# Rotary keys on VectorE in the product's own bank, without a fold product

### What is the reference?

```python
KVC, QC, R = (128, 192, 64)
def _rope(x, L):
    half = x.shape[-1] // 2
    ...
    x1, x2 = (x[..., :half], x[..., half:])
    return jnp.concatenate([x1 * cos - x2 * sin, x1 * sin + x2 * cos], axis=-1)
kv_c = kv @ W_kvc
...
k_rope = kv_c @ W_kr
q_rope = _rope(q_rope, lq)
k_rope = _rope(k_rope, lk)
scale = 1.0 / np.sqrt(HD + R).astype(np.float32)
scores = (jnp.einsum('bhqd,bkhd->bhqk', q_nope, k_nope) + jnp.einsum('bhqr,bkr->bhqk', q_rope, k_rope)) * scale
good = (k_ids <= qs) & (k_ids >= qs - LOOKBACK)
scores = jnp.where(good[:, None, :, :], scores, NEG)
attn = jax.nn.softmax(scores, axis=-1)
```

### What was edited?

The fold product and its matrix are gone. The key product comes first in the round, and the turned latent keys come between the two halves of the first quarter of an output product. VectorE multiplies rows 0 to 63 into `kp`, then rows 64 to 127 into rows 0 to 63 of the product's own PSUM bank, adds the two there, and copies the last column out; the table's last column is scaled by -0.5 once, ahead of the rounds. ScalarE writes the high half on rows 0 to 63 with the last column added, and copies it to rows 64 to 127; VectorE computes the low half from the bank and the last column. In VectorE's and ScalarE's order these stand ahead of the work on the first half of the turned probabilities.

```diff
@@ -391,8 +390,6 @@
                 pool.tensor_copy(identr[:], ident[:])
-                for i in range(2):
-                    pool.tensor_tensor(fold[:, i * R:(i + 1) * R], ident[:, 0:R], ident[:, R:P], ALU.add)
 
@@ -739,9 +736,8 @@
     kvt = sb("kvt", [P, 2, LK + 1], F32R)
     kv_last = sb("kv_last", [P, 4])
     kvr = sb("kvr", [P, 4, 2, KT, KVC], F32R)
-    kp = sb("kp", [P, LM])
-    kp_last = sb("kp_last", [P, 1])
-    kps = sb("kps", [P, LM])
+    kp = sb("kp", [R, LK])
+    kp_last = sb("kp_last", [R, 1])
     krot = sb("krot", [P, LM], F32R)
     krot_lo = sb("krot_lo", [P, LM], F32R)
     qn_l = e.stage[:, 2048:3072].rearrange("p (u n) -> p u n", u=2)
@@ -768,7 +764,7 @@
     qnh_s, qnl_s = sem("queries_high"), sem("queries_low")
     qrh_s, qrl_s = sem("rotary_queries_high"), sem("rotary_queries_low")
     kv_done, kvh_s, kvt_s = sem("kv_done"), sem("kvt_high"), sem("kvt_ready")
-    kr_done, kp_s, kps_s, fold_s = sem("kr_done"), sem("kp_rotated"), sem("kp_shifted"), sem("kp_folded")
+    kr_done, kp_s, kps_s, tk_s = sem("kr_done"), sem("kp_multiplied"), sem("kp_added"), sem("key_table_scaled")
     krh_s, krl_s = sem("rotary_keys_high"), sem("rotary_keys_low")
     kvr_done, kvr_cp = sem("kvr_done"), sem("kvr_copied")
     s_done = sem("scores_done")
@@ -925,12 +921,18 @@
 
                 def rotary_keys(n):
                     dve.wait_ge(kr_done, n + 1)
-                    dve.scalar_tensor_tensor(kp[:], KR[:, 0:LM], KR[:, LM:LK], tk[:, 0:LM], ALU.add, ALU.mult)
-                    dve.scalar_tensor_tensor(kp_last[:], KR[:, LM:LK], -1.0, tk[:, LM:LK], ALU.mult, ALU.mult).then_inc(kp_s, 1)
+                    dve.scalar_tensor_tensor(kp[:], KR[0:R, 0:LK], KR[0:R, LM:LK], tk[0:R, :], ALU.add, ALU.mult).then_inc(kp_s, 1)
+                    dve.wait_ge(kp_s, 3 * n + 1)
+                    dve.scalar_tensor_tensor(KR[0:R, 0:LK], KR[R:P, 0:LK], KR[R:P, LM:LK], tk[R:P, :], ALU.add, ALU.mult).then_inc(kp_s, 1)
+                    dve.wait_ge(kp_s, 3 * n + 2)
+                    dve.tensor_tensor(KR[0:R, 0:LK], KR[0:R, 0:LK], kp[:], ALU.add).then_inc(kp_s, 1)
+                    dve.wait_ge(kp_s, 3 * n + 3)
+                    dve.tensor_copy(kp_last[:], KR[0:R, LM:LK]).then_inc(kps_s, 1)
 
                 def rotary_keys_low(n):
-                    dve.wait_ge(krh_s, n + 1)
-                    dve.tensor_tensor(krot_lo[R:P, :], KR[R:P, 0:LM], krot[R:P, :].bitcast(F32), ALU.subtract).then_inc(krl_s, 1)
+                    dve.wait_ge(krh_s, 2 * n + 1)
+                    dve.scalar_tensor_tensor(krot_lo[R:P, :], KR[0:R, 0:LM], kp_last[:, 0:1], krot[0:R, :].bitcast(F32),
+                                             ALU.add, ALU.subtract).then_inc(krl_s, 1)
 
                 def probs_low(m, k):
                     dve.wait_ge((t0_cp, t1_cp)[k], m + 1)
@@ -995,15 +997,16 @@
                             out_low(n - 3, tile, (s // 4 + (0 if j == 3 else 1)) % 2, jb)
                         if j == 2 and not (isinstance(p, int) and t < 2):
                             residual(t - 2, s // 4, 16 * p)
+                        rotary_keys_low(n)
                         if two:
                             probs_low(n - 2, 0)
-                        rotary_keys_low(n)
-                        if two:
                             probs_low(n - 2, 1)
                         weight_sum(p, n, s)
                         masked_scores(n, u)
 
                 window_centres(0)
+                dve.tensor_scalar(tk[:, LM:LK], tk[:, LM:LK], -0.5, None, ALU.mult).then_inc(tk_s, 1)
+                dve.wait_ge(tk_s, 1)
                 dve.memset(krot_lo[0:R, :].bitcast(F32), 0.0)
                 pair(0)
                 with dve.Fori(1, PAIRS - 1) as p:
@@ -1058,13 +1061,12 @@
                     after(act, o_done, n - 3)
                     act.copy(kvr[:, j].rearrange("p a k c -> p (a k c)"), KVT).then_inc(kvr_cp, 1)
 
-                def shifted_keys(n):
-                    act.wait_ge(kp_s, n + 1)
-                    act.activation(kps[:], kp[:], ACT.Identity, bias=kp_last[:, 0:1]).then_inc(kps_s, 1)
-
                 def rotary_keys_high(n):
-                    act.wait_ge(fold_s, n + 1)
-                    act.copy(krot[:], KR[:, 0:LM]).then_inc(krh_s, 1)
+                    act.wait_ge(kps_s, n + 1)
+                    after(act, s_done, 2 * n)
+                    act.activation(krot[0:R, :], KR[0:R, 0:LM], ACT.Identity, bias=kp_last[:, 0:1]).then_inc(krh_s, 1)
+                    act.wait_ge(krh_s, 2 * n + 1)
+                    act.copy(krot[R:P, :], krot[0:R, :].bitcast(F32)).then_inc(krh_s, 1)
 
                 def copy_probs(m, k):
                     act.wait_ge((t0_done, t1_done)[k], m + 1)
@@ -1096,11 +1098,9 @@
                         if three:
                             out_high(n - 3, t if j == 3 else t - 1, (s // 4 + (0 if j == 3 else 1)) % 2, (j + 1) % 4)
                         copy_keys(n, j)
-                        shifted_keys(n)
+                        rotary_keys_high(n)
                         if two:
                             copy_probs(n - 2, 0)
-                        rotary_keys_high(n)
-                        if two:
                             copy_probs(n - 2, 1)
                         if more:
                             distance(n + 1, p + (s + 1) // 8, (s + 1) % 8)
@@ -1146,6 +1146,7 @@
 
                 def turn_keys(n):
                     after(pe, pt_lo, n - 2)
+                    pe.wait_ge(kvt_s, n + 1)
                     for i in range(2):
                         for k in range(KT):
                             m = (i * KT + k) * KVC
@@ -1160,10 +1161,6 @@
                     pe.wait_ge(qnl_s, n + 1)
                     after(pe, nb_s, n)
 
-                def fold_keys(n):
-                    pe.wait_ge(kps_s, n + 1)
-                    pe.matmul(KR[:, 0:LM], fold[:], kps[:], start=True, stop=True).then_inc(fold_s, 1)
-
                 def rotary_scores(u, g):
                     pe.matmul(S[:, g, :], qrt[:, u, g * P:(g + 1) * P], krot[:], start=False, stop=False)
                     return pe.matmul(S[:, g, :], qrt[:, u, g * P:(g + 1) * P], krot_lo[:], start=False, stop=True)
@@ -1171,6 +1168,7 @@
                 def rotary_scores_wait(n):
                     pe.wait_ge(qrl_s, n + 1)
                     pe.wait_ge(krl_s, n + 1)
+                    pe.wait_ge(krh_s, 2 * n + 2)
 
                 def turn_probs(m, u, keys):
                     pe.wait_ge(pr_s, m + 1)
@@ -1213,19 +1211,20 @@
                         two = not (isinstance(p, int) and n < 2)
                         one_tile = 1 - s // 4
                         two_tiles = s // 4
-                        if j == 3:
-                            if not (isinstance(p, int) and t < 1):
-                                out_product(t - 1, one_tile, FIRST[j], FIRST[j] + 2)
-                        elif not (isinstance(p, int) and t < 2):
-                            out_product(t - 2, two_tiles, FIRST[j], FIRST[j] + 2)
                         rotary_keys(n)
-                        turn_keys(n)
+                        for i in range(2):
+                            if j == 3:
+                                if not (isinstance(p, int) and t < 1):
+                                    out_product(t - 1, one_tile, FIRST[j] + i, FIRST[j] + i + 1)
+                            elif not (isinstance(p, int) and t < 2):
+                                out_product(t - 2, two_tiles, FIRST[j] + i, FIRST[j] + i + 1)
+                            if i == 0:
+                                turn_keys(n)
                         latent_scores_wait(n)
                         latent_scores(u, 0)
                         latent_scores(u, 2)
                         if two:
                             turn_probs(n - 2, u, n + 1)
-                        fold_keys(n)
                         if j >= 2:
                             if not (isinstance(p, int) and t < 1):
                                 out_product(t - 1, one_tile, SECOND[j], SECOND[j] + 2)
```

More of the change, by code:

```diff
@@ L207, in cross_attention @@
     identr = sb("identr", [P, P], F32R)
-    fold = sb("fold", [P, P])
     cx = sb("cx", [P, 2, DC * LK])
@@ L218, in cross_attention, with query_stage @@
     with ExitStack() as qctx:
-        query_stage(nc, qctx, e, qn_d, qr_d, ident, wvo, wkvc, wkr, tk, iota, seg_i, identr, fold, cx, cx_in, area, cxs, cxh_s, cxl_s, qn_out, qr_out,
+        query_stage(nc, qctx, e, qn_d, qr_d, ident, wvo, wkvc, wkr, tk, iota, seg_i, identr, cx, cx_in, area, cxs, cxh_s, cxl_s, qn_out, qr_out,
                     x, ctxT, seg, Wkvc, Wkr2, Wdq, WuqT, WukT, WuvT, Wo, Wqr, tab_k, tab_q, tab_i)
     with ExitStack() as kctx:
-        key_stage(nc, kctx, e, x_mid, qn_d, qr_d, ident, wsum, wvo, wkvc, wkr, tk, iota, seg_i, identr, fold, cx, cx_in, area, cxs, cxh_s, cxl_s, qn_out, qr_out,
```

(5 more changed lines are left out.)

### What did one profiled run look like?

One profiled execution on the slowest core, in us unless ns is written; L12 is line 12 of the kernel. 1 busy time (PEld: TensorE's weight loads), 2 busy tenths in 40 slices (PEclk: granted clock), 3 DMA queues, 4 the chain that ended last, 5 costly groups with the idle time before them and its releaser, 6 DMA issues. The chain is left out here.

```text
span 1315.5 us, 25288 instructions
## 1 busy us (share of the span) xinstructions
PE 1250.8 (95%) x8175; PEld 1006.5 (77%) x8194; DVE 935.6 (71%) x2520; ACT 810.6 (62%) x1691; POOL 779.8 (59%) x609
## 2 busy tenths in 40 slices
PE   6999958999999999999999999979999998899998
PEld 5777747899999999999999999767887886444444
DVE  6656646766666666666666666389999998788885
ACT  5633337877777777777777777245545555566665
POOL 5223348878777877877777778134455554344342
PEclk9999989999999999999999999989999999999999
DMA  7527775444444443443444444351211110000000
GB/s 263 201 97 248 232 237 167 139 143 138 134 130 141 142 136 126 147 142 125 142 140 137 130 138 139 104 209 51 72 48 48 48 48 1 9 24 24 21 19 32
DMA packets 109447, 153.76 MB, mean 117 GB/s; under 512 B 8912, under 2 KB 83024, under 8 KB 107344
## 3 DMA queue, kind: packets, MB, share of 16 engines
q1 hardware_dynamic: 109392, 153.05, 36.1%
HBM read 119.46 MB, written 33.55 MB: 116 GB/s over the span
## 5 line engine op out<-in xcount | busy, mean ns | idle before, releaser
L1203 PE MATMUL ps<-wvo,yt 128*128 128x512 f32 x768 | 209.3, 409 | 1.6 <-DVE yt L946 1.6
L878 POOL TENSOR_TENSOR stage<-stage,rinv 128x1024 f32<-128x1024 f32 x64 | 121.3, 1895 | 121.0 <-ACT stage L1054 113.6
L1203 PEld LDWEIGHTS ps<-wvo,yt 128*128 128x128 f32 x768 | 144.2, 188 | 34.5 <-DVE yt L946 2.0
L1046 ACT ACTIVATE stage<-stage,nb 128x257 f32<-128x257 f32 x256 | 127.5, 500 | 54.0 <-DVE nb L960 54.0
L1650 PE MATMUL s_ps<-self_wqkv,s_xnt 128*128 128x512 f32 x576 | 143.8, 404 | 3.1 <-ACT s_xnt L1564 1.8
L861 POOL TENSOR_TENSOR queries_or_context<-cx,queries_or_context 128x1028 fp32r<-128x1028 f32 x63 | 138.1, 2193 | 0.1
L1650 PEld LDWEIGHTS s_ps<-self_wqkv,s_xnt 128*128 128x128 f32 x576 | 107.2, 190 | 30.1 <-ACT self_wqkv L1621 1.8
L1157 PE MATMUL ps<-kvt,qn 128*128 128x256 f32 x768 | 128.4, 289 | 0.9 <-POOL qn L872 0.9
L937 DVE TENSOR_TENSOR pt<-ps,pt 128x512 fp32r<-128x512 f32 x128 | 88.3, 691 | 54.9 <-ACT pt L1073 52.9
L960 DVE CUSTOM_DVE_ANT_0 stage<-ps,stage 128x256 f32<-128x256 f32 x256 | 109.8, 480 | 8.8 <-issue 8.7
L1134 PE MATMUL ps<-queries_or_context,wkvc 128*128 128x258 f32 x768 | 104.3, 286 | 10.6 <-PEq L319 10.6
(11 more groups left out here) (226 smaller groups left out, 3174.0 us busy)
## 6 DMA issues: line engine op xcount, KB each, us to landing
cx<-in_ctxT SPq DMA_DIRECT2D x64, 514.0 KB, 4.2
qn_d<-stage SPq DMA_DIRECT2D x8, 2048.0 KB, 6.4
stage<-qn_d SPq DMA_DIRECT2D x128, 128.0 KB, 2.3
stage<-qr_d SPq DMA_DIRECT2D x128, 128.0 KB, 2.7
stage<-in_Wffn SPq DMA_DIRECT2D x64, 192.0 KB, 2.8
stage<-in_Wffn SPq DMA_DIRECT2D x16, 768.0 KB, 4.7
qr_d<-ln_buf SPq DMA_DIRECT2D x32, 256.0 KB, 4.6
ln_buf<-in_x SPq DMA_DIRECT2D x16, 256.0 KB, 6.0
```

The costliest lines, as they stand in the source:

```text
L878: pool.tensor_tensor(pr[:, u, :, 0:LM], pr[:, u, :, 0:LM], rinv[:, u, :].rearrange("p (a b) -> p a b", b=1).to_broadcast([P, 4, LM]), ALU. ...
L1046: last = act.activation(pr[:, u, g, :], pr[:, u, g, :], ACT.Exp, bias=nb[:, u, g:g + 1], scale=-1.0, accum_out=rsum[:, u, g:g + 1])
L1203: last = pe.matmul(CB, yt[:, ty, b, k, :], wvo[:, a, head(k), :], start=(k + i == 0), stop=(k == H - 1 and i == 2))
```

### How fast was the old version?

| what | number |
|---|---|
| median of three runs (lowest, highest) | 1320.27 us (1319.12 to 1321.63) |
| the profiled execution's own time, its span | 1317.35 us, 1315.5 us |
| busy share of the span | TensorE 95%, VectorE 71%, ScalarE 62%, GpSimd 59% |
| busy in the 100 us from 530 to 630 us | TensorE 100.00 us, VectorE 66.83 us, ScalarE 74.83 us, GpSimd 78.48 us |
| granted clock in that stretch | 1.00 |

### What did the forecast say?

The prediction took TensorE to set the pace: 0.25 (fold) + 0.19 (wait) - 0.07 (head cost) = 0.37 us a round, times 64 about 24 us, so 1320 - 24 = 1296 us, range 1288 to 1309 us.

### What happened to the run time?

Change in run time: -1.9%.

The kernel after takes 1294.18 us (median of four runs, 1293.35 to 1294.43), against 1319.69 us before in the same comparison: a ratio of 0.9814, with a 95% interval of 0.9802 to 0.9825. That is 25.5 us less. The profiled execution took 1293.35 us, its span was 1291.6 us.

What follows compares the result with a forecast made beforehand.

Steps and rivals of the forecast that it cites:

- TensorE sets the pace: In the stage of 64 rounds, TensorE runs with hardly a gap; VectorE is busy about two thirds, ScalarE about three quarters.
- the fold's time counts in full: In every round, removing the fold product saves TensorE 0.25 us, from its start to the second output product's start.
- the new work fits on VectorE: Three operations of about 0.49 us and a 0.15 us copy fill most of VectorE's 1.39 us wait for the key product.
- about 1 us: Forecast margin in each round by which the rotary keys' low half is ready before the rotary scores need it.
- the extra 0.19 us of the output product behind the fold: Second output product, 1.59 against 1.40 us: mostly a wait for the rotary keys' low half, which should go.
- the price of the fold: TensorE time per round credited to removing the fold product itself: 0.25 us, read from start to start.
- the sum: Net gain per round: 0.25 + 0.19 - 0.07 = 0.37 us, times 64 about 24 us.
- the fold alone would surely bring 16 us: The sure part over 64 rounds: the fold product's removal alone gives 16 us, so 1304 us.
- the earlier key product: Key product 1.4 us earlier in the round; with the chain over TensorE gone, the low-half wait should go.
- the key product at the head of the round would wait up to 0.08 us for the latent keys: New cost at the round's head: third key matmul needs the latent keys' low half; up to 0.08 us allowed.

### Why was the prediction right in its time and wrong in three of its steps?

The main cause: the fold product, in which TensorE added the swapped half of the rotary keys to the first in each of the 64 rounds, cost TensorE about 0.40 us in a steady round, and the change took it away together with the order that made the rotary keys ready only just in time. A product of the fold's kind put back at its old place in the changed kernel, with no one waiting for it, lengthened the steady rounds from 9.61 to 10.01 us and the kernel from 1294.18 to 1315.58 us: 21.4 of the 25.5 us.

**That TensorE sets the pace, that with earlier rotary keys the fold's time counts in full, and that the new work fits on VectorE: right.** Steady rounds went from 10.07 to 9.61 us. VectorE's four operations on the rotary keys took 1.64 us, and the keys' low half, the last part to be made, was ready 1.38 us before TensorE loaded weights for the rotary scores; in each fourth round, in which VectorE adds a residual first, 0.87 us before. The prediction had counted on about 1 us.

**That the extra 0.19 us of the output product behind the fold (1.59 us, the round's first output product 1.40 us) was mostly a wait for the rotary keys' low half: wrong, and with it the price of the fold.** With that wait taken out of the old kernel and the fold kept, the product was still 1.59 us long and the kernel took 1318.55 us against 1318.46. Without the fold the same product is 1.47 us, with a fold put back 1.56 us, and the turned probabilities ahead of it go from 0.79 to 0.87 us. So 0.25 us, read from the fold's start to the next start, was too little for the fold: part of its time lies in its neighbours' rows, and the whole is about 0.40 us. That the sum came out well was partly luck: 0.12 of the 0.19 us, and 0.08 us in the turned probabilities, were TensorE's own time that went away with the fold, though no one had waited in it. Two smaller misses also offset each other: the sum took 0.37 us in 64 rounds, 24 us, and it was 0.46 us in 57 rounds, 26 us.

The Trainium skill says in "FP8 and Floating Point Precision", section "TensorE Precision Notes", that a true fp32 product takes four passes through the array. At 2.4 GHz, the level at which the steady rounds of both kernels were granted their clock (1.00), 256 columns would by that rule take 4 x 256 / 2.4 = 427 ns, an estimate; the rounds' 0.40 us is near it, the 0.25 us read from the rows is not.

**That the fold alone would surely bring 16 us: wrong.** With only the fold taken out of the old kernel, and everything else in its old order, the gain was 6.6 us, because the weights of the rotary scores were loaded 3.96 us behind the rotary key product as before, and TensorE stood idle for the rest. In the old kernel the chain that makes the rotary keys and TensorE's own work ended within 0.03 us of each other (with the wait taken out the load came 3.93 us behind the key product), so shortening either alone brought little. Both parts of the new order were needed as the kernel stands: with the key product back behind the first output product the changed kernel took 1315.52 us, since in each fourth round a residual stood behind the rotary keys on VectorE and TensorE waited 1.37 us for it; with ScalarE's and VectorE's work on the turned probabilities put back ahead of the rotary keys' halves it took 1319.68 us, no faster than the kernel before. The prediction named the earlier key product, but gave the order of the probabilities no price; measured, that order is worth the whole gain.

In the last of these runs the high half of the rotary keys had its input at 604.44 and started at 606.08, behind a copy that was still waiting. The Trainium skill says the same of the queues, in "TensorE: Matmul & The Clock Gate", section "Architectural detail: the array is 16× 32×32, not 1× 128×128": ScalarE and VectorE are strictly first in, first out; the trace agrees.

**That the key product at the head of the round would wait up to 0.08 us for the latent keys (the sum took 0.07 us): not seen.** The key product takes 0.37 us from start to start in both kernels.

What stays open: the changed kernel with a fold put back is still some 3 us faster than the old one (1315.58 against 1318.46 us, ratio 0.9959 to 0.9992), 0.06 us a round. By the rows the latent scores shorten from 0.80 to 0.72 us, the output product behind the fold from 1.59 to 1.56 us, and the split output product lengthens from 1.40 to 1.46 us; why was not tried. Nor is it known why, with the probabilities put back ahead, the load of the rotary scores' weights followed the low half by 0.23 us in the loop's rounds and by 0.07 us in the last eight, which stand outside the loop; that is about a third of what that run lost in a round.

### What carries over to other kernels?

Where an engine runs without gaps, look at the join ahead of which it would next have to wait, and at how much earlier the other chain ends there: the rotary keys' low half ended 0.12 us before the load for which it was needed, as it also did with the fold alone taken out, when that load had to wait, so there was no margin; taking work off TensorE alone left a hole (6.6 us gained), and only with an earlier chain as well did it bring 25.5 us. Price a matmul by the length of the round with and without it, not by its own row: here 0.25 us in its row and 0.40 us in the round. In an in-order engine, an operation that waits for something late should stand behind the one whose input is already there: that exchange alone made the difference between 1294 and 1320 us.

### What did the runs show of the hardware?

An fp32 product of two recorded matmuls of 254 columns lengthened the group ahead of it by 0.08 us and the one behind it by 0.09 us, beside its own 0.25 us.

Behind a hole in the weight loads the first matmul started 0.04 us after its load (607.16 and 607.20, the old kernel without the fold); behind an output product in the full stream it started 0.21 us after it (613.57 and 613.78, the kernel before). So a hole of half a microsecond in the weight loads costs somewhat less than it shows. The distance is short without a hole too: behind the turned probabilities, eight matmuls of 128 columns, the output product started 0.03 us after its load (605.76 and 605.79, the kernel after).

On VectorE an operation that waits for the one before it starts 0.03 to 0.04 us after that one's recorded end (603.32 behind 603.28, 603.86 behind 603.83, 604.32 behind 604.28), while one that does not wait starts 0.08 us ahead of it (601.37, with the operation before it ending at 601.45). So such a wait costs about 0.11 us here, an estimate from these starts. The first two of the three also read other partitions than the operation before them; the third, the copy of the last column, does not and starts as late. The Trainium skill, "VectorE: DVE Perf Modes", section "The DRAIN you can't avoid", tells of eight copies that took as long with a semaphore after each as with one after the last; in this trace operations without a wait start earlier than those with one, and the measurement decides for this kernel.
